# Attention scores in strips: the last two groups of every fourth strip as 384 and 256 columns in place of 512 and 128

### Which function is being tuned?

```python
def _L0_attn_ref(x, W, b):
    f = jnp.einsum('bsd,hd->bsh', x, W) + b
    e = jnp.einsum('bih,bjh->bij', f, f) + distance_bias(x.shape[1], f.dtype)[None]
    attn = jax.nn.softmax(e, axis=-1)
    a = jnp.einsum('bij,bjh->bih', attn, f)
    return a
...
x = x + _L0_attn_ref(_layernorm(x, axis=-1), L0_attn_W, L0_attn_b)
x = x + _L0_ffn_ref(_layernorm(x, axis=-1), L0_ffn_weight)
```

### What does the change do?

Strip I has I + 1 tiles. With groups of four, the strips 4, 8, ... 28 end in a group of four tiles and a group of one. After the change they end in a group of three tiles (384 columns) and one of two (256 columns). The first column of a group is now that of `tiles_of`. The band of such a strip, which reached over the border of the last two groups, lies in the last group alone; the last group now has a tile off the diagonal, and so a part in the column maxima. Fold 8, which reads the column maxima of tiles 24 to 27, therefore waits for group (28, 7) in place of (28, 6), as do two loads of x into the place where tiles 24 to 27 of f were.

```diff
+def tiles_of(I, cc):
+    alone = I % 4 == 0 and I > 0
+    lo = 4 * cc - (1 if alone and cc == I // 4 else 0)
+    hi = min(I, 4 * cc + 3) - (1 if alone and cc == I // 4 - 1 else 0)
+    return lo, hi + 1
+
 def width(I, cc):
-    return P * (min(I, 4 * cc + 3) - 4 * cc + 1)
+    lo, hi = tiles_of(I, cc)
+    return P * (hi - lo)
 
 def has_band(I, cc):
-    return cc == I // 4 or (I % 4 == 0 and cc == I // 4 - 1)
+    return cc == I // 4
...
                 eng.dma_start(
-                    es_d[I * P:(I + 1) * P, cc * 512:cc * 512 + width(I, cc)],
+                    es_d[I * P:(I + 1) * P,
+                         tiles_of(I, cc)[0] * P:tiles_of(I, cc)[1] * P],
                     er_dst(g)).then_inc(d_er[SLOT[i]], 16)
-            eng.wait_ge(p_er, SIDX[(28, 6)] + 1)
+            eng.wait_ge(p_er, SIDX[(28, 7)] + 1)
...
                 if has_band(I, cc):
-                    if cc == I // 4:
-                        bw = min(n, BWID)
-                        b0 = BWID - bw
-                    else:
-                        bw = MAXD - 1
-                        b0 = 0
+                    bw = min(n, BWID)
+                    b0 = BWID - bw
                     eng.tensor_tensor(dst[:, n - bw:n], dst[:, n - bw:n],
                                       band[:, b0:b0 + bw],
                                       ALU.add).then_inc(v_diag, 1)
...
                 if m:
-                    c0 = cc * 512
+                    c0 = tiles_of(I, cc)[0] * P
...
                         fT4[:, I, h, :],
-                        fT4[:, 4 * cc:4 * cc + n // P, h, :],
+                        fT4[:, tiles_of(I, cc)[0]:tiles_of(I, cc)[1], h, :],
                         start=(h == 0), stop=(h == NH - 1))
...
                             if (nb, pos) == (0, 2):
-                                fold(8, 24, 28, (28, 6))
+                                fold(8, 24, 28, (28, 7))
                             if (nb, pos) == (0, 6):
                                 fold(9, 28, 30, (29, 7))
```

### What did one profiled run look like?

How to read it: one execution, slowest core, us unless ns; L and a number is a source line. 1 busy time by engine, 2 the same in 40 slices (tenths; PEclk the granted TensorE clock), 3 DMA queues, 4 the chain that set the end, 5 groups by cost and what they waited for, 6 DMA issues and landing times.

```text
span 942.3 us, 15277 instructions; the slowest of 8 cores (938.8 to 942.3 us)
## 1 busy us (share of the span) xinstructions
PE 924.5 (98%) x4699; PEld 452.6 (48%) x4699; DVE 569.0 (60%) x909; ACT 317.7 (34%) x485; POOL 284.6 (30%) x306
## 2 busy tenths in 40 slices
PE   6999999999999998999999999999999999999998
PEld 6764444444444445544444444444444444444443
DVE  5767667978786467745545545546456466456433
ACT  3645554343433454433133133133133132132110
POOL 4211131313132222251232333334334344244220
PEclk9999999999999999999999999999999999999999
DMA  8589999999878238799989999999979978977332
GB/s 270 206 230 246 224 282 219 300 233 271 169 213 199 90 135 263 239 287 239 226 218 237 190 252 239 202 238 239 238 202 235 251 192 234 243 197 199 103 81 75
DMA packets 246127, 202.69 MB, mean 215 GB/s; under 512 B 153632, under 2 KB 217504, under 8 KB 244000
## 3 DMA queue, kind: packets, MB, share of 16 engines
q1 hardware_dynamic: 174976, 107.34, 49.2%
q10 hardware_dynamic: 60032, 58.72, 23.9%
q0 software_dynamic: 11040, 35.66, 11.1%
HBM read 111.22 MB, written 53.48 MB: 175 GB/s over the span
## 4 chain that ended last, share of the span: by engine, by line
PE 92%; DMA 3%; DVE 1%; POOL 1%; ACT 1%; issue 1%; SPq 0%; DVEq 0%; ACTq 0%; POOLq 0%
PE pb L1176 45%; PE pb L1011 23%; PE pb L1083 11%; PE pb L994 11%; DMA xe<-x 1%; DMA fst<-ft 1%; POOL acc L418 1%; POOL acc L431 0%; PE pb L972 0%; PE pb L1068 0%; ACT pTa L863 0%; PE pb L1047 0%; PE pb L1059 0%; PE pb L1029 0%; DVE cmax L518 0%
## 5 line engine op out<-in xcount | busy, mean ns | idle before, releaser
L1011 PE MATMUL pb<-fT 128*128 128x512 bf16 (+3 forms) x1152 | 231.7, 361 | 0.3 <-ACT fT L800 0.3
L1176 PE MATMUL pb<-f,pTa 128*128 128x512 bf16 x1024 | 229.6, 379 | 1.1 <-ACT er L822 1.1
L1176 PE MATMUL pb<-f,pTb 128*128 128x512 bf16 x1024 | 228.4, 379 | 0.0
L1011 PEld LDWEIGHTS pb<-fT 128*128 128x128 bf16 x1152 | 110.0, 98 | 116.0 <-issue 0.5
L670 DVE SCALAR_TENSOR_TENSOR o<-pb,st,xres 128x512 f32<-128x512 f32 x64 | 48.1, 751 | 187.9 <-PE pb L1176 183.8
L1176 PEld LDWEIGHTS pb<-f,pTb 128*128 128x128 bf16 x1024 | 100.3, 99 | 117.1
L1176 PEld LDWEIGHTS pb<-f,pTa 128*128 128x128 bf16 x1024 | 100.1, 99 | 116.8 <-issue 1.3
L392 POOL DMA_DIRECT2D escr<-er x128 | 69.8, 546 | 235.5 <-ACT er L822 160.1
L994 PE MATMUL pb<-ln1T,WT 128*128 128x512 bf16 (+1 forms) x640 | 114.1, 337 | 1.5 <-ACT fT L800 1.0
L1083 PE MATMUL pb<-wqT,ln2T 128*128 128x512 bf16 x512 | 115.6, 379 | 0.0
L418 POOL TENSOR_TENSOR acc<-pTb 128x1792 f32<-128x1792 bf16 (+7 forms) x15 | 50.7, 3382 | 193.0 <-ACT pTb L863 193.0
(11 more groups left out here) (91 smaller groups left out, 551.9 us busy)
## 6 DMA issues: line engine op xcount, KB each, us to landing
escr<-er POOLq DMA_DIRECT2D x105, 256.0 KB, 5.4
out<-outb SPq DMA_DIRECT2D x31, 512.0 KB, 5.7
xres<-x SPq DMA_DIRECT2D x30, 512.0 KB, 7.6
xb<-x SPq DMA_DIRECT2D x27, 512.0 KB, 5.8
fst<-ft SPq DMA_DIRECT2D x16, 512.0 KB, 5.9
wst<-wt SPq DMA_DIRECT2D x8, 512.0 KB, 14.6
escr<-eB POOLq DMA_DIRECT2D x15, 256.0 KB, 2.4
eB<-escr ACTq DMA_DIRECT2D x2, 1856.0 KB, 19.2
```

Of the source, the lines that this page charges most:

```text
L1011: inst = eng.matmul(bk[:, 0:n].rearrange("p (a x) -> p a x", x=P), fT4[:, I, h, :], fT4[:, 4 * cc:4 * cc + n // P, h, :], start=(h == 0), ...
L1176: inst = eng.matmul(bank[2 * (t % 2) + nb][:, :], pT[t % 2][:, j * P:(j + 1) * P], f_sb[:, j * D + nb * 512:j * D + (nb + 1) * 512], start ...
```

### How long did it take before?

| | |
|---|---|
| time, median of 3 runs | 944.42 us (942.45 to 945.96) |
| time of the profiled execution | 943.84 us |
| its span, slowest core | 942.3 us |
| TensorE busy (matmul) | 924.5 us, 98% |
| VectorE busy | 569.0 us, 60% |
| ScalarE busy | 317.7 us, 34% |
| GpSimd busy | 284.6 us, 30% |
| score matmuls (line 1011) | 231.7 us, from 34.4 to 369.4 us |

### What was predicted before the run?

TensorE was taken to set the pace, so only its own work or waits count: 0.5 us from the late folds plus 0.1 us from the last copy, +0.6 us (0.07%), gave 945.0 us, range 942.8 to 947.2.

### Faster or slower?

The kernel needs nearly the same time, 0.38% more.

| | before | after |
|---|---|---|
| time, median | 944.09 us (942.45 to 946.5) | 948.03 us (946.34 to 951.42) |
| ratio | | 1.0038, 95% interval 1.0025 to 1.005 |
| time of the profiled execution | 943.84 us | 946.78 us |
| span of its slowest core | 942.3 us (core 1) | 945.2 us (core 2) |
| granted clock of the cores, mean over the span | 0.996 to 1.000 | 0.993 to 0.998 |

The change makes the kernel 3.9 us slower: less than half a per cent, but outside the range of 942.8 to 947.2 us, and well over the 0.6 us of the forecast. In 12 executions of the experiments the cores of one die or of both show a lower mean granted clock (0.845 to 0.982) and the time is 981 us or more; all medians, ratios and means here leave these out.

What follows compares the result with a forecast made beforehand.

Steps and rivals of the forecast that it cites:

- TensorE's own work stays the same: Score matmuls of seven strips: 598 ns before and 599 ns after per pair, 56 pairs, +0.06 us, so nothing.
- VectorE's shifted operations stay off the path of the score stage: Score stage: seven band additions lost, seven maxima of 128 columns gained, 0.1 to 0.3 us each; TensorE waits for none, worth nothing.
- The eighth fold comes 1.6 us later, the wait of 0.94 us at the ninth takes up part of it, and 0.5 us is left: End of scores: eighth fold starts at 374.2 instead of 372.56, ninth at 375.5 instead of 374.99, 0.5 us later.
- A longer last copy: ScalarE's last copy, ahead of the first attention matmul: adds 0.1 us.
- The sum has one price for a wait, its length: End of scores: 1.6 us of lateness, 0.94 us of waiting absorbed, plus the copy's 0.1 us; sum +0.6 us, 0.07%.
- The strongest way to the other side: Late fold pushes back row of maxima, exponentials, GpSimd's sums; 5 us of new waits, 949.8 us; slower got 0.05.

### Why was the prediction wrong: it priced the wait and left out the clock?

The changed kernel is slower by 3.9 us (ratio 1.0038, 1.0025 to 1.005), where 0.6 us was forecast. The main cause is TensorE's clock. The eighth fold (four transposes of the column maxima between the first attention matmuls) now waits for VectorE's last group, and this one wait of 2.2 to 2.3 us stands where there had been two of 0.65 to 0.94 us. In the traces of the changed kernel the clock then falls from 2.4 to 1.2 GHz on all eight cores; in that of the kernel before it fell on two. On the slowest core the same work behind the fold takes 2.7 us longer. Filling that wait with ten useless matmuls kept the clock at full speed and brought the kernel back to the time of before (ratio 0.9994, 0.9968 to 1.002).

- **TensorE's own work stays the same: right.** The forecast was that swapping matmuls of 512 and 128 columns for 384 and 256 costs nothing. The four forms kept their mean durations of 379, 326, 273 and 219 ns, and the line's busy time is 231.7 us in both kernels. With the change in six of the seven strips alone, and the last left as it was, the kernel took 945.59 us against 945.76 us of the kernel before (ratio 0.9991, 0.9966 to 1.0015). The Trainium skill, page TensorE: Matmul & The Clock Gate, section "Wait — 56ns, not 53.3ns?", has a fixed cost of some 2.5 ns for each matmul on top of its columns; by that rule, too, a swap that keeps the number of matmuls and of columns is free.
- **VectorE's shifted operations stay off the path of the score stage: right.** With the last two folds put twelve matmuls later, so that neither waits, the median span of a core is 1.6 us under that of the kernel before with the old groups (512 and 128 columns) and 1.65 us with the new ones (384 and 256).
- **The eighth fold comes 1.6 us later, the wait of 0.94 us at the ninth takes up part of it, and 0.5 us is left: right.** On a core whose clock held until then, the eighth fold started 2.93 us behind the first attention matmul instead of 1.40, and the ninth 4.26 us instead of 3.83, so 1.5 and 0.4 us later. A longer last copy, put at 0.1 us, does not show: the wait for it is 1.1 to 1.5 us on the cores of either kernel.
- **The sum has one price for a wait, its length: the step that failed.** The forecast took 1.6 us of lateness, let the next wait absorb 0.94 us, and counted 0.5 us. That treats two short waits and one long wait as alike but for their total; the clock had no term. On the slowest core of the changed kernel TensorE waits 1.36 us for the last copy, does two matmuls, waits 2.33 us, and runs at 1.2 GHz until about 379.7 us. From the start of the eighth fold to the transpose behind the next fourteen attention matmuls it takes 6.57 us for what were 3.89 us of work before: 2.7 us that the sum did not have. In the stretch from 370 to 400 us the granted clock is 0.94 on six cores and 0.89 on two, a loss of at most 1.8 and 3.3 us. Over many executions on one chip the mean granted clock of a core went from 0.99805 to 0.99603, which is about 1.9 us of the 2.45 us by which a core's span grew; the other 0.6 us are near the forecast's. By the Trainium skill, page TensorE: Matmul & The Clock Gate, section "Terms", the penalty is about the time at the reduced clock times (1 - K/N), so half of it here. The slowest core agrees: some 5.8 us of work at half clock would be 2.9 us by that rule, and the work took 2.7 us longer.
- **Why 2.45 us on a core are 3.1 to 3.9 us of the time: in part open.** The metric is the slowest of eight cores. In the traced execution that core was one of the two with 0.89, and it also came last to the attention matmuls, at about 371 us; the other core with 0.89 came there at 368.36 us and ended 2.2 us earlier. Over the executions on one chip the mean clock of the slowest core fell from 0.9961 to 0.9940, which is 2.0 us and hardly more than on the average core. So the clock does not explain why the time grew by more than the median span.
- **The strongest way to the other side: the wrong mechanism.** It had the late fold push back the exponentials and GpSimd's sums, with 5 us of new waits in later strips. (5 us on top of 945.0 would be 950.0 us, not the 949.8 us given.) None appear: TensorE's wait on GpSimd's sums is 1.1 us on every core, as before. With the fold just as late and the idle time filled with matmuls, the time is that of before, so what stands behind the fold did not suffer from its lateness in a way that these runs can tell. Where the folds and the row of maxima were put later still, that wait did grow, to 2.1 to 2.4 us on the cores where it was longest.

Two runs together show the cause. The kernel before, with old groups and TensorE made to wait for VectorE's last row maximum ahead of the fold, took 949.55 us against 945.76 us (ratio 1.0035, 1.0007 to 1.0062), with the clock at 0.94 or under on all eight cores: so the wait is enough, without the new groups (it came out 0.4 us longer than in the changed kernel). The changed kernel with that wait filled by matmuls lost neither the clock nor the time: so it is the idle time that costs, and not the late fold.

What stays open is where the clock begins to fall. With the short waits of the kernel before it fell on two cores in one traced execution and on six in one of the kernel with six strips changed, at equal times on average. No run varied the length of the wait in steps. But single waits of TensorE elsewhere in the traces, behind the first 34 us and away from the folds, say that it doesn't take two: behind waits of 2.12, 2.18, 2.44, 2.53, 3.22 and 3.35 us the clock fell to 0.50, each on one core; behind two of 2.11 us, one of 2.15 us and those of 1.9 us and less it stayed at 1.00. So a single wait of 2.3 us lies where this can be expected on some cores; that it fell on all eight here goes with the wait ahead of it, which no run took away alone.

### What carries over to other kernels?

On a kernel in which TensorE is busy 98% of the span, price a new wait of TensorE twice: by its length, and by the stretch at half clock that may follow, here 3 to 7 us long and so up to 1.8 to 3.3 us of loss for 2.3 us of waiting. Here the long wait stood behind another with only two matmuls between them, but single waits of 2.1 to 3.4 us elsewhere dropped the clock too. Look at the granted clock of narrow stretches on every core, as a share of busy time hides it. Work that hangs on another engine's backlog is best put a few matmuls later in TensorE's order: moving two folds from positions 2 and 6 to 14 and 18 brought the kernel before from 944.4 to 942.5 us (ratio 0.9976, 0.996 to 0.9993). Look then for the waits that this makes further down: here one on GpSimd grew from 1.1 us to as much as 2.4 us.

### What did the runs show of the hardware that was not expected?

- Waits of 1.1 to 1.5 us (the longest of them with some 0.2 us of a matmul whose record is missing) and 2.2 to 2.7 us with two matmuls between them brought the granted clock to 0.50 on every core in all the traces that had them: two of the changed kernel and one of the kernel before with the wait alone. Where only the first of the two was left (the folds put twelve matmuls later, in either kernel, or the second wait filled with matmuls), the clock was 1.00 in 370 to 400 us on all eight cores of each trace.
- The clock can fall once TensorE is at work again, and it stays down through dense work: in the trace of the changed kernel it fell 0.5 to 1.3 us behind the start of the fold on six cores and in the wait on two; on the slowest core of the changed kernel TensorE was busy 2.00 of 2.00 us in the stretches from 374 to 380 us, at 0.50, 0.50 and 0.58.
- Much the same waits can go either way. In one execution of the kernel before, core 3 waited 1.29, 0.65 and 0.94 us and kept its clock; core 5 waited 1.13 and 0.81 us and was at 0.50 in 372 to 374 us. The Trainium skill, page TensorE: Matmul & The Clock Gate, section "What's actually happening", says that the gate follows how busy the engine has been lately, and that the moment of a transition varies from run to run; that two cores of one execution differ after much the same waits goes with it.
